# Attention's start and its maxima: two batches projected in succession, stacks copied by four heads, row maxima divided by GpSimd

## The edit

- q and k are laid out by four heads (a group of 32 partitions), not by eight; each stack copy moves 32 partitions, 32 KB, and there are 48 for a batch instead of 24. Batch 0's copies are issued for the first four-head groups first; the scores of slots 0 to 7 wait for these alone.
- Batch 1 is projected directly behind batch 0's mixture outputs, ahead of body 0, into buffers of its own; the rest of the layer norm's statistics and the last residual go into bodies 0 and 1.
- `cut_maxima` moves from VectorE to GpSimd, the first half ahead of the mask of pair 6, the second ahead of that of pair 1.
- In `sync`, batch 0's first maxima are issued between batch 1's keys and its queries.
- GpSimd's memsets are reordered; the value buffers come first.

```diff
             for b in range(B):
-                steps_in = ("xt", "p1", "s1", "p0", "s0") if b == 0 else ("xt", "p0", "s0", "p1", "s1")
+                steps_in = ("xt", "p1", "s1", "p0", "s0") if b < 2 else ("xt", "p0", "s0", "p1", "s1")
                 if b < 2:
-                    at_body, at_slot = ((-1,) * 5, (0, 1, 2, 3, 4)) if b == 0 else ((-1, 0, 0, 0, 0), (5, 0, 1, 2, 3))
+                    at_body, at_slot = (-1,) * 5, tuple(range(5 * b, 5 * b + 5))
...
                     residual(2)
                     residual(3)
                     stats_take(dve, n + 1, 1)
-                    first_batch[n + 1]["vector"](dve)
+                    first_batch[n + 1]["vector"](dve, 0)
                     residual(4)
                     residual(5)
+                    first_batch[n + 1]["vector"](dve, 1)
+                    residual(6)
+                    first_batch[n + 1]["vector"](dve, 2)
                     stats_finish(dve, n + 1, 1)
-                    stats_take(dve, n + 1, 2)
-                    stats_finish(dve, n + 1, 2)
-                    residual(6)
-                    residual(7)
-                    stats_take(dve, n + 1, 3)
-                    stats_finish(dve, n + 1, 3)
+                    leftover[n + 1] = residual
                     return
...
-                job(*jobs_at(-1, 5)[0])
-                pe.wait_ge(x_done[n], T)
+                pe.wait_ge(x_done[n], T - TB)
+                pe.wait_ge(s["misc_read"], 10)
+                for m in range(2):
+                    pe.wait_ge(stack_begun[m], FOURS_IN)
                 for i in BODIES[1:]:
-                    if maxing(i):
+                    if i and maxing(i):
                         for m in range(2):
-                            pe.wait_ge(stack_in[m], STACK_DMAS * (i + 1))
+                            pe.wait_ge(stack_in[m], stacks_landed(i))
                     for hh in range(H):
                         mx, ex = maxing(i), exp_at(i, hh)
+                        if (i, hh) == (0, HALF):
+                            for m in range(2):
+                                pe.wait_ge(stack_rest[m], FOURS_IN)
+                        if (i, hh) == (0, LAG):
+                            pe.wait_ge(x_done[n], T)
...
                 for i in BODIES[1:]:
                     for hh in range(H):
+                        if (i, hh) == (0, 10):
+                            leftover[n](B - 1)
+                        if (i, hh) in ((0, 13), (0, 15)):
+                            stats_take(dve, n, 2 + (hh - 13) // 2)
+                        if (i, hh) == (1, 4):
+                            stats_finish(dve, n, 2)
+                            stats_finish(dve, n, 3)
...
-                        def after_unit(unit):
-                            if hh == HALF:
-                                cut_maxima(i, 0, unit + 1)
-                            elif hh == 0 and i:
-                                cut_maxima(i - 1, 1, unit + 1)
-
                         if maxing(i):
-                            row_maxima(i, hh, after_unit)
-                            if hh % HALF == HALF - 1:
-                                cut_maxima(i, hh // HALF, 0)
...
+                def cut_maxima(b, half):
+
+                    m_steps = Chain(pool, s["m_steps"], 4 * (2 * b + half))
+                    v = row_max[:, b % 2].rearrange("p k (a h) -> p k a h", a=2)[:, :, :, QUARTER * half:QUARTER * half + QUARTER]
+                    c = [m_cut[:, half, :, :, r, :] for r in range(3)]
+                    pool.wait_ge(s["max_read"], 3 * (H * b + HALF * half + HALF))
+                    if b:
+                        pool.wait_ge(s["misc_mm"], ORDER[f"m{half}", b - 1] + 1)
+                    m_steps(pool.tensor_copy(c[0], v))
+                    m_steps(pool.tensor_tensor(m_left[:], v, c[0], ALU.subtract))
+                    m_steps(pool.tensor_copy(c[1], m_left[:]))
+                    m_steps.mark(pool.tensor_tensor(c[2], m_left[:], c[1], ALU.subtract))
+
                 for i in range(B + 1):
                     keys_next = 1 if i >= 1 and i + 1 < B else 0
                     if i:
+                        cut_maxima(i - 1, 1)
                         causal(i - 1, 1)
...
                     if i:
                         for pair in range(4, PAIRS):
+                            if pair == 6 and i < B:
+                                cut_maxima(i, 0)
                             causal(i - 1, pair)
...
-                        for a in range(2):
-                            engine.dma_start(to[b % STACKS][64 * a + DH * r:64 * a + DH * r + DH, :, :],
-                                             cut[64 * a:64 * a + 64, m, part, :]).then_inc(stack_in[m], 16)
+                        for a, u in itertools.product(range(2), fours):
+                            first = 64 * a + 32 * u
+                            landed = (stack_begun, stack_rest)[u] if b == 0 else stack_in
+                            engine.dma_start(to[b % STACKS][64 * a + DH * r:64 * a + DH * r + DH, QUARTER * u:QUARTER * u + QUARTER, :],
+                                             cut_of(b)[first:first + 32, m, part, :]).then_inc(landed[m], 16)
...
+                for fours in ((0,), (1,)):
+                    for part in range(3):
+                        for m in (1, 0):
+                            stack_part(sp, 0, m, part, fours)
                 for part in range(3):
-                    for m in (1, 0):
-                        stack_part(sp, 0, m, part)
-                for m in range(2):
-                    for part in range(3):
-                        stack_part(sp, 1, m, part)
+                    stack_part(sp, 1, 1, part)
+                maximum(0, 0)
+                for part in range(3):
+                    stack_part(sp, 1, 0, part)
                 for i in BODIES[1:]:
                     if 1 <= i <= B:
                         maximum(i - 1, 1)
                     if i >= 1 and i + 1 < B:
                         for part in range(3):
                             stack_part(sp, i + 1, 1, part)
-                    if 0 <= i < B:
+                    if 1 <= i < B:
                         maximum(i, 0)
                     if i + 2 < B:
                         for part in range(3):
                             stack_part(sp, i + 2, 0, part)
```

More of the change, by code:

```diff
@@ L72, in rotary_constants @@
     freqs = np.arange(S, dtype=np.float32)[None, :] * inv_freq[:, None]
-    dim = (np.arange(P) // (H // 2)) % DH % (DH // 2)
+    dim = (np.arange(P) // (H // 4)) % DH % (DH // 2)
     c[:, R_COS:R_COS + S] = np.cos(freqs)[dim]
-    upper = (np.arange(P) // (H // 2)) % DH >= DH // 2
+    upper = (np.arange(P) // (H // 4)) % DH >= DH // 2
     c[:, R_SIN:R_SIN + S] = np.sin(freqs)[dim] * np.where(upper, 1, -1)[:, None]
@@ L252, in build @@
         swapped_first = carve(arena3, 8192, (2, S))
+        swapped_second = carve(arena3, 9216, (2, S))
+        cut_second = carve(arena3, 6144, (2, 3, S), BF16)
         cut = sb("cut", [P, 2, 3, S], BF16)
@@ L432, in build @@
         first_batch = {}
+        leftover = {}
         taken = set()
@@ L1037, in vector @@
                     for m in range(2):
[L1038 to L1041, removed]
+                        w = wqkv[:, m * D:m * D + D].rearrange("p (a h d) -> p a d h", a=4, d=DH)
+                        for half in range(4):
+                            nc.vector.tensor_copy(wqk[:, m, :].rearrange("p (a d h) -> p a d h", a=4, d=DH)[:, half], w[:, half])
+                            turned = wqk_turned[:, m, :].rearrange("p (a d h) -> p a d h", a=4, d=DH)[:, half]
                             nc.vector.tensor_copy(turned[:, 0:DH // 2], w[:, half, DH // 2:])
@@ L1321, in tensor @@
                     if b == 5 and n + 1 in first_batch:
-                        first_batch[n + 1]["tensor"](pe)
+                        first_batch[n + 1]["tensor"](pe, 0)
                     if b >= 4:
@@ L1329, in tensor @@
                     last.then_inc(s["y_mm"], 1)
+                if n + 1 in first_batch:
+                    first_batch[n + 1]["tensor"](pe, 1)
             return dict(sync=lambda sp: None, vector=vector, scalar=scalar, tensor=tensor, gpsimd=gpsimd)
@@ L1346, in attention, with stacks_landed @@
             m_in = [sem(f"a{n}_m_in{i}") for i in range(2)]
+            stack_begun = [sem(f"a{n}_stack_begun{i}") for i in range(2)]
+            stack_rest = [sem(f"a{n}_stack_rest{i}") for i in range(2)]
             HALF, QUARTER = H // 2, H // 4
             BODIES = range(-1, B + 2)
-            STACK_DMAS = 16 * 2 * len(Q_PART)
+            FOURS_IN = 16 * 2 * len(Q_PART)
+            def stacks_landed(b):
+                return 2 * FOURS_IN * b
             LAG = 12
@@ L1386, in misc_bank @@
                 first_tail = ORDER["n0", B - 1]
-                if m < 6:
-                    return (7, 2, 3, 5, 7, 5)[m]
+                if m < 10:
+                    return (7, 2, 3, 5, 7, 5, 2, 3, 7, 5)[m]
```

(116 more changed lines are left out.)

## What the kernel has to compute

```python
xn = _layernorm(x)
q, k, v = split(xn @ w_qkv)                # each to (8, 16, 512, 8)
q, k = _apply_rope(q, cos, sin), _apply_rope(k, cos, sin)
scores = einsum('bhqd,bhkd->bhqk', q, k) * 8 ** -0.5
scores = where(causal, scores, finfo.min)
out = einsum('bhqk,bhkd->bhqd', softmax(scores), v)
x = x + out.reshape(8, 512, 128) @ w_out
```

## Where the time went without the edit

| | |
|---|---|
| time, median of 3 runs | 1014.45 us (1012.81 to 1014.7) |
| the profiled execution | 1012.51 us, span 1010.8 us |
| TensorE busy | 777.5 us (77%) |
| VectorE busy | 681.9 us (67%) |
| ScalarE busy | 506.6 us (50%) |
| GpSimd busy | 428.9 us (42%) |
| row maxima, L1558, 512 scans | 221.7 us busy, 486 ns each |
| exponentials, L1650 | 178.5 us busy |
| TensorE's granted clock from 543 to 560 us | 0.50 |
| stack copies `arena<-cut` | 192 of 64.0 KB |

### One profiled run, no edit

The page is one execution under the profiler, slowest core; times in us unless marked ns, Lnnn a source line. Parts: engine busy times, 40 slices in busy tenths (PEclk is TensorE's granted clock), DMA queues, the critical chain, the costliest instruction groups (busy, mean ns, idle before and its releaser), DMA issues.

```text
span 1010.8 us, 18696 instructions
## 1 busy us (share of the span) xinstructions
PE 777.5 (77%) x5564; PEld 509.5 (50%) x5564; DVE 681.9 (67%) x2438; ACT 506.6 (50%) x1370; POOL 428.9 (42%) x499
## 2 busy tenths in 40 slices
PE   4679883798298970499666988988989899729977
PEld 3578773547197760377641323333323333317757
DVE  4566554775955548866397887888888898566634
ACT  5323331606033323766411466767667677677660
POOL 1047773400177772311165576476475633261100
PEclk9989997795599995699985588989889899959999
DMA  5831114002011113000023342241222400000002
GB/s 153 232 82 51 49 47 100 1 1 83 6 46 51 50 39 84 0 1 1 1 37 40 59 57 35 33 62 32 40 46 30 56 4 3 2 0 1 1 2 84
DMA packets 53426, 42.95 MB, mean 42 GB/s; under 512 B 9861, under 2 KB 48722, under 8 KB 53328
## 3 DMA queue, kind: packets, MB, share of 16 engines
q1 hardware_dynamic: 46784, 31.74, 15.7%
q0 software_dynamic: 4992, 9.32, 3.6%
q10 hardware_dynamic: 1552, 0.70, 0.3%
HBM read 18.27 MB, written 11.40 MB: 29 GB/s over the span
## 4 chain that ended last, share of the span: by engine, by line
PE 43%; DVE 19%; issue 13%; ACT 9%; POOL 8%; DMA 4%; SPq 1%; ACTq 1%; DVEq 0%; POOLq 0%
PE psum L1493 6%; POOL arena L828 5%; PE psum L1433 4%; PE psum L1478 3%; DVE cst L1558 3%; PE psum L1264 3%; PE psum L745 3%; PE psum L1465 3%; PE psum L1227 2%; PE psum L1236 2%; POOL result_rows L836 2%; DVE half_stats L446 2%; DVE x L695 2%; PE psum L1327 2%; PE psum L783 2%
## 5 line engine op out<-in xcount | busy, mean ns | idle before, releaser
L1558 DVE CUSTOM_DVE_ANT_0 cst<-psum,rot 128x512 bf16<-128x512 f32 (+3 forms) x512 | 221.7, 486 | 51.4 <-PE psum L1465 47.7
L1650 ACT ACTIVATE arena<-psum 128x512 f32<-128x512 f32 (+1 forms) x384 | 178.5, 529 | 56.0 <-PE psum L1478 50.0
L1465 PE MATMUL psum<-arena 48*128 48x512 bf16 (+3 forms) x512 | 122.4, 329 | 26.3 <-DVE row_max L1558 19.7
L828 POOL DMA_INDIRECT arena<-xhat_rows,gather_row x78 | 77.1, 989 | 154.3 <-DVE scatter_row L645 131.1
L1478 PE MATMUL psum<-arena 51*128 51x512 bf16 (+3 forms) x512 | 114.6, 313 | 8.5 <-ACT arena L1650 7.1
L1745 POOL TENSOR_SCALAR_AFFINE_SELECT arena<-arena 128x384 f32<-128x384 f32 x128 | 63.8, 523 | 122.5 <-ACT arena L1650 122.5
L1493 PE MATMUL psum<-arena 128*32 128x512 f32 (+3 forms) x1024 | 99.1, 486 | 1.9 <-POOL arena L1748 1.9
L836 POOL DMA_INDIRECT result_rows<-arena,scatter_row x78 | 78.2, 1003 | 30.1 <-issue 22.0
L795 PE MATMUL psum<-arena 128*128 x624 | 89.2, 286 | 0.0
L783 PE MATMUL psum<-arena 128*128 128x128 f32 x624 | 87.1, 284 | 2.3 <-DVE arena L657 2.1
L716 ACT ACTIVATE arena<-psum,gate_b1T 128x128 f32<-128x128 f32 x156 | 48.9, 364 | 65.8 <-PE psum L783 65.8
(11 more groups left out here) (249 smaller groups left out, 1657.3 us busy)
## 6 DMA issues: line engine op xcount, KB each, us to landing
arena<-cut SPq DMA_DIRECT2D x192, 64.0 KB
xhat_rows<-xh SPq DMA_DIRECT2D x16, 256.0 KB, 2.3
arena<-result_rows SPq DMA_DIRECT2D x8, 512.0 KB, 6.0
x<-in_L_attn_x SPq DMA_DIRECT2D x4, 512.0 KB, 7.7
arena<-in_L_ffn_w SPq DMA_DIRECT2D x1, 2048.0 KB, 9.8
out<-x SPq DMA_DIRECT2D x4, 512.0 KB, 3.2
arena<-xhat_rows,gather_row POOLq DMA_INDIRECT x78, 2.6
result_rows<-arena,scatter_row POOLq DMA_INDIRECT x78, 2.3
```

The costliest lines, as they stand in the source:

```text
L828: pool.indirect_dma_start(xg[:, j % AHEAD, :], None, xhat_dram, bass.IndirectOffsetOnAxis(gather_row[:, j:j + 1], 0)).then_inc(gathered[j ...
L1465: mm = pe.matmul(to[:, col:col + (k + 1) * P], q_stack[b % STACKS][rows, h, k * P:k * P + P], k_stack[b % STACKS][rows, h, 0:(k + 1) * P], ...
L1558: last = nc.vector.tensor_tensor_reduce(masked_scores[:, number % 2, col:col + n_keys], frm[:, col:col + n_keys], mask[:, S - n_keys:], 1. ...
L1650: nc.scalar.activation(prob_e[g % 2][:, j, first:last], bank[MAX_BANKS + number % EXP_BANKS][:, 0:last - first], ACT.Exp, scale=DH ** -0.5 ...
```

## Forecast, written ahead of the run

The prediction saw SyncE's DMA queue, with 48 copies a batch, using up the start's gain: start 0 to 5 us won, 2 to 6 and 3 to 10 lost, VectorE 3 to 8 won; about 3 us slower, 1017.5 us, range 1003 to 1027.

## Measured

Slower: a run takes 4.5% more time than it did.

The change makes the kernel slower: 1059.64 us (median of 9 runs, 1055.15 to 1064.29) against 1013.95 us (median of 10 runs), a ratio of 1.0454 with a 95% interval of 1.0431 to 1.0478. The profiled execution has a span of 1054.4 us against 1010.8.

What follows compares the result with a forecast made beforehand.

Steps and rivals of the forecast that it cites:

- The start: Attention's start: 0 to 5 us won by earlier scores, 2 to 6 us lost on batch 0's late second maxima.
- The loss of the later batches: Steady batches: maxima slip 2 to 3 us behind query copies, costing 3 to 10 us in all.
- The queue's price follows the count, not the bytes: SyncE's DMA queue: 48 copies a batch, not 24; a 64 KB copy holds it 0.61 us, a 12 KB copy 0.77.
- A half-size copy holds the queue 0.60 to 0.65 us: SyncE's queue before batch 1's scores: 96 stack copies and two of maxima at this estimated price end at 576 to 581.
- Batch 0's second maxima (the row maxima of its last eight heads) leave at about 594 us: SyncE's queue: issued behind batch 2's 24 query copies, when batch 0's exponentials want them near 590 us.
- The late maxima cost 0.5 to 2 us in each of five batches: Steady batches: query copies hold the queue until about 672, not 664.85; maxima slip 2 to 3 us against 1.5 in hand.
- VectorE's relief is worth 3 to 8 us, part of it given back by the mask that waits behind the division: Batch starts: GpSimd takes the maxima's cuts, 0.4 to 1.1 us won a batch; sums wait for the mask behind them.
- The first scores come near 535 us: Attention's start: 24 half-size copies for the first eight heads clear the 10.00 us tail and land near 535, not 542.24.
- Batch 1's early projection, with the smaller copies, brings the second batch's scores 5 to 12 us forward: Second batch: projections leave the scores' path, bringing scores some 5 to 12 us forward, though queue issue uses up the gain.

## Review

### Why the prediction was wrong

The main cause: a batch's q and k go to their stacks by 48 DMAs instead of 24, all issued in order by one queue, SyncE's, which takes 0.72 us for each 32 KB copy where it took 0.66 for a 64 KB one. That is 34 us of issue for each batch of 41 us. The row maxima, issued behind them on the same queue, and the stacks themselves come late, and TensorE waits. With these copies alone undone the changed kernel took 1011.78 us instead of 1059.64; with these copies alone split in the kernel before, it took 1061.09. The loss has two parts: with the maxima alone moved to ScalarE's queue the changed kernel took 1031.47 us, so some 28 us (24.8 between the profiled executions) come from maxima standing behind copies; the other 18 us arise at the start, where the stack copies of batches 0 and 1 themselves are late.

Two terms of the forecast's sum failed. The start, put at 0 to 5 us won and 2 to 6 lost, lost 21.6 us. The loss of the later batches, put at 3 to 10 us, was 20.2. Step by step, each step in a few words first:

- *The queue's price follows the count, not the bytes*: right in the main, and it carries the result. Splitting the copies in the kernel before cost 47 us, with as many bytes moved. The smaller copy was even a little dearer.
- *A half-size copy holds the queue 0.60 to 0.65 us*: too low. It measured 0.72. The 0.61 us is only the time of a 64 KB copy's instruction; the row that the forecast read, 12 copies in 7.88 us, gives 0.66 from one to the next, and the row beside it 0.77 for a 12 KB copy. So the estimate lay below both. Over 24 copies the error is about 2 us, over the 98 issues of the start 7 to 12 us: batch 1's last copy was forecast for 576 to 581 us and ended at 589.94, of which 2.07 are a later first copy.
- *Batch 0's second maxima (the row maxima of its last eight heads) leave at about 594 us*: they left at 610.48. Besides the price, a step was missing. In batch 2's query rotation on GpSimd, the operation that writes the first part may only begin once batch 1's query copies have landed; it waited 24.99 us for them and the queue then paused from 589.94 to 593.04. The forecast treated the queue as fed at all times, and GpSimd's masks as free of it. So the maxima of batch 0 were 21.6 us late. With all maxima moved to ScalarE's queue the kernel still ran 17.7 us late some batches on: the forecast looked for the start's loss in late maxima, and most of it was that of late stacks.
- *The late maxima cost 0.5 to 2 us in each of five batches*: the mechanism was right, the term was too small. The first of the five cost 6.3 us, the others 2.8 to 4.0, together 20.2. The forecast let the maxima slip 2 to 3 us and subtracted a slack of 1.5. In fact the whole stretch from the rotation's second operation to the maxima's issue grew from 12.5 us (656.97 to 669.48) to 17.2 (639.24 to 656.45). Taking the maxima off this queue brought a steady batch from 44.4 to 41.4 us (40.96 before), so this was most of the steady loss.
- *VectorE's relief is worth 3 to 8 us, part of it given back by the mask that waits behind the division*: right, at the low end. The cutting of the maxima into parts moved to GpSimd alone gave 3.3 us (ratio 0.9964, 0.995 to 0.9978).
- *The first scores come near 535 us*: they came at 538.39. Of the 3.4 us, 2.07 are a later first copy, most of it since the layer before ended later in this execution (its rows are already shifted by some 1.5 us at 499 us), and the rest is mainly the copy's price. The gain of 4 us was real and worth nothing, as from 541 us on the chain of waits ran through the queue's copies for batch 1.
- *Batch 1's early projection, with the smaller copies, brings the second batch's scores 5 to 12 us forward*: it did not. Its first copy left at 553.95 us, behind the 48 of batch 0, against 550.65 before. With whole copies it won nothing either: its first copies left 16 us earlier, but its query copies stood behind batch 0's first maxima, which the new order puts ahead of them, and were issued only by 570.80 us, against 566.84 for all of batch 1's before. That kernel's ratio was 0.9987, against 0.9964 for the cutting on GpSimd alone; the two were not measured against each other, so the small difference is only indicated.

The direction was forecast, with a chance of one half, and the size was not: 3 us forecast, 45.7 measured, outside the range to 1027. (The low end of 1003 doesn't follow from the sum either, whose terms give 1006 at the least.) The forecast had found the shared in-order queue, but priced it with a hopeful rate and followed it only as far as its first late item. With 34 of 41 us filled, the queue had no slack for an item with a deadline in its middle.

The Trainium skill, page "Trainium Kernel Development and Optimization", section "Key Constraints", says that DMAs issued from the queues of SyncE, ScalarE and GpSimd all run on the same 16 engines, and that issuing from several at once "only saves the sequencer's issue time". The runs agree, and here that time was what was short: the engines' share fell from 15.7% to 10.1% while the queue became the bound, and moving 32 small DMAs to ScalarE's queue gave 28 us.

### What to carry to other kernels

Count the DMA instructions of each period, multiply by the issue interval of the nearest row (from one start to the next, not the instruction's own time) and compare with the period: halving the size of a copy to get an earlier start doubles the queue's load for the whole loop. Where small copies with a deadline share an in-order queue with bulk copies, the price of the bulk is a delay of those; here putting them on another queue gave 28 of 46 us back. Two things that no run tested: issuing them ahead of the bulk, and splitting only the first batch's copies, to win the start alone.

### What the runs showed that was not expected

- A smaller copy held SyncE's queue longer: 64 KB took 0.61 us (0.65 to 0.66 from one to the next), 32 KB of four heads by eight rows 0.67 (0.72), 32 KB of eight heads by four rows 0.63 (0.67), 12 KB of maxima 0.77 from one to the next. What in the copy's shape sets this stays open.
- The same 31.7 MB in nearly as many packets took 15.7% of the DMA engines' span as 64 KB copies and 10.1% as 32 KB copies (11.1% where the kernel before had its copies split, in exactly as many packets), and the tail from the start of the last issue to the first score matmul fell from 10.1 us to 2.6. From 540 to 860 us the engines were busy 10 to 14% with the small copies, so the issue rate, not the engines, was their limit; why the larger held the engines longer was not tested.
- The cutting of the maxima was slow on VectorE where GpSimd's rotation ran beside it, which is at most batches' start: the last operation (L1579) took 0.18 us at best and 1.10 at 666.05. GpSimd's rotation ran then, from 665.84 for 1.27 us, so both ended within 0.05 us of each other; on GpSimd the same operation never took over 0.26 us. The Trainium skill, page "SBUF — State Buffer", section "SBUF: two separate sides", says of the port pair that the two engines share that it is an exclusive lock, "not a bandwidth split", for a VectorE operation with two inputs in SBUF against one of GpSimd that reads SBUF. The trace agrees: L1579 has two such inputs. Both rows in the kernel before:

```profile
665.84 1.27 POOL L1791 TENSOR_TENSOR cut<-raw,arena 128x512 bf16<-128x512 f32 x1
666.05 1.10 DVE L1579 TENSOR_TENSOR m_cut<-m_left,m_cut 128x32 bf16<-128x32 f32 x1
```
